# The bias of a recurrence: from a one-row TensorE product to the bias operand of tanh

**Trace summary.** One profiled execution on the slowest core, in us unless ns is written; L12 is line 12 of the kernel. 1 busy time (PEld: TensorE's weight loads), 2 busy tenths in 40 slices (PEclk: granted clock), 3 DMA queues, 4 the chain that ended last, 5 costly groups with the idle time before them and its releaser, 6 DMA issues.

```text
span 492.3 us, 13522 instructions
## 1 busy us (share of the span) xinstructions
PE 404.7 (82%) x5364; PEld 304.0 (62%) x5364; DVE 283.1 (57%) x1113; ACT 225.7 (46%) x908; POOL 164.7 (33%) x213
## 2 busy tenths in 40 slices
PE   2566499995987999994877888979989889999855
PEld 1124276753863776673737757768778756787744
DVE  1687758596356674677778376663736224726220
ACT  1334463548344745564545447373523532625212
POOL 4197704074112580034304203451341500323351
PEclk9858699999897999998898899999999999999978
DMA  7900000000000000000036617053452530353700
GB/s 215 402 12 1 2 0 1 1 0 1 0 3 0 2 0 2 1 1 1 2 87 129 133 34 141 3 130 47 94 83 67 108 88 0 89 111 87 121 9 26
DMA packets 44051, 27.46 MB, mean 56 GB/s; under 512 B 35411, under 2 KB 40532, under 8 KB 43476
## 3 DMA queue, kind: packets, MB, share of 16 engines
q1 hardware_dynamic: 43988, 26.60, 23.2%
HBM read 17.16 MB, written 9.44 MB: 54 GB/s over the span
## 4 chain that ended last, share of the span: by engine, by line
PE 44%; issue 18%; DVE 18%; ACT 8%; POOL 5%; DMA 5%; SPq 1%; POOLq 0%; ACTq 0%; DVEq 0%
PE bank L704 10%; PE bank L714 9%; DVE bank L1716 4%; PE bank L887 4%; DMA v_by_token<-xn_tok 4%; PE bank L807 3%; ACT state L1194 3%; PE bank L898 3%; PE bank L642 2%; PE bank L868 2%; POOL sums_words L574 2%; PE bank L648 2%; PE bank L620 2%; DVE x L1546 2%; PE bank L658 1%
## 5 line engine op out<-in xcount | busy, mean ns | idle before, releaser
L1194 ACT ACTIVATE state<-bank 128x4 f32<-128x4 f32 x512 | 91.2, 178 | 129.0 <-DVE bank L1716 125.3
L1716 DVE TENSOR_TENSOR bank<-bank,state 128x4 f32<-128x4 f32 x511 | 84.9, 166 | 87.9 <-ACT state L1194 83.3
L574 POOL TENSOR_TENSOR sums_words<-sums_words,own_token 128x512 f32<-128x512 f32 x32 | 32.6, 1050 | 164.1 <-DVE sums_words L1603 164.1
L714 PEld LDWEIGHTS bank<-w,hg_words 128*128 128x128 f32 x512 | 63.8, 196 | 15.4 <-issue 14.9
L704 PE MATMUL bank<-hnT,w 128*128 128x512 f32 x128 | 67.5, 645 | 6.7 <-ACT hg_words L1096 6.7
L807 PE MATMUL bank<-xn2T,w_qkv 128*64 128x128 f32 x1024 | 63.1, 283 | 8.0 <-ACT heads_words L1108 5.1
L807 PEld LDWEIGHTS bank<-xn2T,w_qkv 128*64 128x64 f32 x1024 | 58.7, 143 | 16.3 <-DVE xn_tok L1613 9.1
L714 PE MATMUL bank<-w,hg_words 128*128 128x128 f32 x512 | 64.1, 280 | 0.3 <-ACT hg_words L1096 0.3
L1096 ACT ACTIVATE hg_words<-bank 128x256 f32<-128x256 f32 x128 | 48.3, 382 | 16.2 <-PE bank L704 15.8
L1108 ACT ACTIVATE heads_words<-bank,bqk 128x128 f32<-128x128 f32 x128 | 39.2, 368 | 15.8 <-PE bank L807 15.8
L455 POOL TENSOR_TENSOR rstd<-var,exps 128x4 f32<-128x4 f32 x12 | 12.3, 1022 | 94.0 <-DVE var L1227 94.0
(11 more groups left out here) (143 smaller groups left out, 564.4 us busy)
## 6 DMA issues: line engine op xcount, KB each, us to landing
v_by_token<-xn_tok SPq DMA_DIRECT2D x16, 512.0 KB, 5.2
w<-v_by_token SPq DMA_DIRECT2D x64, 128.0 KB, 3.7
w<-in_w SPq DMA_DIRECT2D x2, 1024.0 KB, 9.0
w_qkv<-in_w_qkv SPq DMA_DIRECT2D x1, 1536.0 KB
ew<-in_experts SPq DMA_DIRECT2D x4, 257.5 KB, 3.0
x_tok<-in_x SPq DMA_DIRECT2D x4, 256.0 KB, 3.7
w_out<-in_w_out SPq DMA_DIRECT2D x1, 1024.0 KB
out_x<-hnT SPq DMA_DIRECT2D x8, 128.0 KB, 3.3
```

The source lines that it names most:

```text
L574: nc.gpsimd.tensor_tensor(pex[:, j, r].rearrange("p n (a g t) -> p (n a g) t", a=2, t=TB), sc1[:, j, r].rearrange("p n g -> p (n g)").unsq ...
L714: mm = pe.matmul(bank[3 + i % 2][:, b * D:(b + 1) * D], hg[:, (FT * i + f) % 4, b * P:(b + 1) * P], w2[:, e, f, :], start=(f == 0 and b == ...
L1194: nc.scalar.activation(state[:, t // P, :, t % P], PX[t // P % 2][:].rearrange("p (b t) -> p b t", b=B)[:, :, t % P], ACT.Tanh).then_inc(c ...
L1716: nc.vector.tensor_tensor(now, now, prev, ALU.add).then_inc(chain_sum, 1)
```

**Old kernel.**

| what | value |
|---|---|
| time, median of 3 runs | 489.09 us (487.97 to 493.41) |
| the profiled execution's own time | 494.18 us |
| its span in the profile | 492.3 us |
| PE (TensorE) busy | 404.7 us, 82% of the span |
| DVE (VectorE) busy | 283.1 us, 57% |
| ACT (ScalarE) busy | 225.7 us, 46% |
| POOL (GpSimd) busy | 164.7 us, 33% |
| tanh of the recurrence (ACT), 512 times | 91.2 us, mean 178 ns |
| add of the recurrence (DVE), 511 records | 84.9 us, mean 166 ns |
| first and last tanh start | 14.1 us, 341.6 us |
| mean granted TensorE clock | 0.932 |

**Computes.**

```python
def _L0_attn_ref(x, W_state, b_state, W_gate, b_gate):
    px = jnp.einsum('btc,dc->btd', x, W_state) + b_state
    g = jax.nn.sigmoid(jnp.einsum('btc,dc->btd', x, W_gate) + b_gate)

    def step(state, inp):
        p_t, g_t = inp
        state = jnp.tanh(p_t + state)
        return (state, g_t * state)
    ...
```

**Modification.** The bias product into the bank is gone, and the product with `w_state` opens the accumulation itself. The tanh takes its bias from the first column of `cols0`, which has held the same bias all along. The tile `b_state` (one row), its load and its input array are dropped.

```diff
-        b_state = sb("b_state", 1, D)
...
                     early = [(w_state[:], "w_state"), (cols0[:], "cols0"), (w_in, "w_in"),
-                             (rows0, "rows0"), (b_state[:], "b_state"), (w_op[:], "w_op"), (w_router[:], "w_router"),
+                             (rows0, "rows0"), (w_op[:], "w_op"), (w_router[:], "w_router"),
                              (w_gate[:], "w_gate")]
...
-        N_EARLY, N_MOE, N_LATE = 8 * 16, 2 * 16, 13 * 16
+        N_EARLY, N_MOE, N_LATE = 7 * 16, 2 * 16, 13 * 16
...
                 if c >= 2:
                     pe.wait_ge(chain_state, (c - 1) * P)
-                pe.matmul(PX[c % 2][:], b_state[:], ones[:].unsqueeze(1).broadcast_to([1, B, P]), start=True,
-                          stop=False, skip_group_check=True)
                 pe.matmul(PX[c % 2][:], w_state[:], xnT[:, c].rearrange("p b t -> p (b t)"),
-                          start=False, stop=True, skip_group_check=True).then_inc(px_ready, 1)
+                          start=True, stop=True, skip_group_check=True).then_inc(px_ready, 1)
...
                 nc.scalar.activation(state[:, t // P, :, t % P], PX[t // P % 2][:].rearrange("p (b t) -> p b t", b=B)[:, :, t % P],
-                                     ACT.Tanh).then_inc(chain_state, 1)
+                                     ACT.Tanh, bias=cols0[:, 0:1]).then_inc(chain_state, 1)
```

More of the change, by code:

```diff
@@ L1781 @@
                            a["L0_ffn_ln2_b"]], 1),
-        "b_state": a["L0_attn_b_state"][None, :],
         "rows0": rows(a["L0_ffn_in_proj_b"], a["L0_ffn_out_proj_b"], a["L0_attn_b_gate"]),
```

**After the run.** New time over old: 1.0277, so slower.

The changed kernel took 505.5 us (median of 4, 501.56 to 505.71), against 491.21 us for the kernel before (median of 4, 487.97 to 493.41): a ratio of 1.0277, 95% interval 1.0189 to 1.0366 (the ratios here are estimated over all runs of both kernels, not from the two medians). It is 14 us slower. The 489.09 us that the forecast started from is the median of the first three of these four runs. The profiled execution after took 505.45 us, with a span of 503.7 us (492.3 before) and the same mean granted clock, 0.932.

What follows compares the result with a forecast made beforehand. The prediction took the front to follow the recurrence's steps, with TensorE sharing the expert stage's pace with them. It summed 2.07 + 1.1 + 0.2 = 3.4 us, so 489.1 - 3.4 = 485.7 us, range 481.5 to 490.2 us.

Steps and rivals of the forecast that it cites:

- The step that failed: In the recurrence's tanh: the added column operand was expected to keep its duration, so nothing was counted for it.
- The sum of what goes away: Start, expert stage and load of b_state: 2.07 + 1.1 + 0.2 = 3.4 us gained.
- the two later products: Third and fourth bias products, in the expert stage: 1.12 us each, half counted, 1.1 us for both.
- the first term: At the start, the first chunk's one-row bias product on TensorE: 2.07 us, wholly on the path.
- The load's 0.2 us: Dropped load of b_state: may bring the last early weight some tenths sooner, 0.2 us counted.
- The other side named: Front and tanhs: slower 384-column passes, 1.5 us, and 10 ns on each of 512 tanhs, 5 us; about 492 us.
- Its first half: In the front: without the removed product's work on TensorE, four 384-column passes may take twice as long, 1.5 us given back.

**Why the prediction was wrong.**

It forecast 485.7 us, a gain of 3.4 us on 489.1 us, with a range up to 490.2 us; the kernel took 505.5 us, 14 us more than the 491.21 us before.

**The main cause.** A column operand makes each of the recurrence's 512 tanhs 90 ns longer, 268 instead of 178 ns, and the recurrence waits for it: a bare step, one in which neither engine has other work to do or to wait for (add, tanh, and the waits between), takes 0.505 us instead of 0.414. With the operand alone, the bias product left in place, the kernel took 508.58 us against 491.54; with two operands the tanh took 358 ns and the kernel 526.16 us. With a number in the instruction in place of the column the tanh stayed at 178 ns and the kernel took 486.76 us. So it is the column operand itself that costs, not the adding, and not this tile or value. That the engine spends the time on fetching it is the plain reading; the runs show only its price.

**The step that failed.** The prediction said that the change adds "a column operand to a tanh that already takes one", and put nothing down for it. The tanh before took none: its row on the page of the kernel before names only `bank` as read, while an ACT instruction with a bias column names that too, as `bqk` in the second row:

```profile
L1194 ACT ACTIVATE state<-bank 128x4 f32<-128x4 f32 x512 | 91.2, 178 | 129.0 <-DVE bank L1716 125.3
L1108 ACT ACTIVATE heads_words<-bank,bqk 128x128 f32<-128x128 f32 x128 | 39.2, 368 | 15.8 <-PE bank L807 15.8
```

The price stood in the same trace too. Two rows of the kernel before on ACT copying 128 x 256 numbers out of PSUM (minimum/median/maximum ns) show it, the first an identity with a bias and a scale column, both of the tile `cols`, the second a plain copy with neither:

```profile
L1012 ACT ACTIVATE hnT<-bank,cols x8: 558/563/575, 56.6 to 169.6; 128x256 f32<-128x256 f32 x8
```

```profile
L1011 ACT COPY heads_words<-bank x8: 367/367/368, 45.3 to 143.5; 128x256 f32<-128x256 f32 x8
```

563 - 367 = 196 ns for two columns, 98 ns for one, if the two operations cost the same otherwise. 512 of them are 50 us, and where a step of the recurrence is bare, the whole of it is on the path. The Trainium skill, in "ScalarE: Activation LUTs", section "What ACT_TABLE_LOAD costs", puts each `[128,1]` pointer operand of an ACTIVATE at about 93 ns; the runs agree, at 90 ns.

**The sum of what goes away** was right in size. The terms were 2.07 us at the start, 1.1 us for the two later products and 0.2 us for the load, together 3.4 us; with the product and its load taken away and nothing put in, the kernel went from 491.54 to 488.34 us, 3.2 us less. The first add came 2.27 us sooner in the changed kernel, 2.0 us of it by the missing product, as the first term says. The load's 0.2 us is not shown: with the product and its load in place and a column as the tanh's bias, TensorE issued its first product at 9.37 us, sooner than the changed kernel did without the load (9.43) and than the kernel before with it (9.70), so this start moves by as much between executions. Between steps 128 and 300, where the two later products went, the recurrence of the kernel with only the product and load gone gained 4.5 us on the kernel before, more than the 2.24 us of both products, and gave 1.2 us back later. These are two single executions, whose spans lie 7.5 us apart (492.3 and 484.8 us) where the medians lie 3.2 us apart; the 1.1 us are neither confirmed nor refuted, and that the sum hit the 3.2 us so closely may be luck in part.

**The other side named** had the right mechanism in one half and the wrong size. It allowed the tanh 10 ns more and let all 512 count, 5 us; the tanh took 90 ns more, of which two fifths reached the recurrence's length (18.7 of 46 us, with the operand alone). Its first half was that the four 384-column passes behind the first products stay slow because TensorE, without the bias product, had worked less. They took 1.56 us before and after. The other executions show that the product doesn't decide it: with the product in place and the column operand they took 2.93 us, with the product missing 1.56 us (no bias) and 2.92 us (a number as bias). Later in the front four such passes took 2.93 us in the changed kernel instead of 2.08, as the granted clock was at the lower of its two levels from 19.6 us on, against 22.1 us before. This isn't the cause of the loss: in the kernel with a number as bias both sets of passes were slow (2.92 and 2.93 us), and it was faster than the kernel before all the same, 486.76 against 491.54 us.

**Why less than half.** Two pairs of kernels differ in the column operand alone: with the bias products in place the operand made the recurrence 18.7 us longer, without them 18.3 us. In both, the steps that have nothing else to wait for paid in full. From step 64 to step 300, where the experts run, these are 114 steps and they took 11.0 us more, while the other 122 got 9.6 us shorter in the first pair and 6.3 us in the second. The plain reading is that those steps wait for work of the expert stage, and that a recurrence that is late waits for it less; which wait gave way was not shown. After step 300 nothing was given back: the steps that wait for nothing else took 8.2 us more, the others 3.8 and 0.8 us more. After the recurrence the kernels take about the same: 148.9 us from the start of the last tanh to the end in the changed kernel, 147.7 with the operand alone, 148.3 with the product gone alone, 147.8 with two operands; 150.7 in the profiled execution of the kernel before; where those 2 us come from is open.

**What to carry to other kernels.**

Before an operand is added to an instruction that runs hundreds of times in a serial chain, count the chain, not the engine: ACT was idle more than half of the time, and 90 ns more per step still cost 17 us (508.58 against 491.54 with the operand alone). One product of 2 us at the start and three more off or nearly off the path were the cheaper way to add the bias: taking all four and their load away gave only 3.2 us. Whether an instruction already takes a column operand is read from its row, which names every tile it reads, and its price from two rows of the same shape, one with and one without.

**What the runs showed of the hardware.**

A tanh on 128 x 4 numbers from PSUM took 178 ns with no column operand, 268 ns with one and 358 ns with two: the prices add up. A number in the instruction added no time (178 ns with 0.05). For a small tile the operand is half as much again as the whole instruction, and in a bare step nothing hides it: the gap ahead of each bare tanh stayed 0.24 us, and the wait of the next add grew by the operand's whole 0.09 to 0.10 us.

Where ACT does have work of another stream right behind a tanh, that instruction starts before the tanh has ended. The kernel before, then the changed kernel:

```profile
300.98 0.18 ACT L1194 ACTIVATE state<-bank 128x4 f32<-128x4 f32 x1
301.05 0.36 ACT L1108 ACTIVATE heads_words<-bank,bqk 128x128 f32<-128x128 f32 x1
```

```profile
304.20 0.27 ACT L1191 ACTIVATE state<-bank,cols 128x4 f32<-128x4 f32 x1
304.36 0.36 ACT L1105 ACTIVATE heads_words<-bank,bqk 128x128 f32<-128x128 f32 x1
```

The overlap is 0.11 us in both, and the next instruction starts 0.07 us after the tanh's start without the operand and 0.16 us after it with one. Over all such places (214 and 218 of the 512 tanhs) the medians are 108 and 106 ns of overlap and 70 and 162 ns from start to start. So the overlap doesn't hide the operand: the engine gives up the 0.09 us even where it has other work at hand. The Trainium skill's page "ScalarE: Activation LUTs", in the section "What ACT_TABLE_LOAD costs", says that back-to-back ACTIVATEs overlap by about 93 ns; these rows show a little more. Between bare steps there is none, as the add stands between two tanhs.
